# Attention scores contracted over 64 rows, alternating between the halves of the array

**Trace summary.** The page is one execution under the profiler, slowest core; times in us unless marked ns, Lnnn a source line. Parts: engine busy times, 40 slices in busy tenths (PEclk is TensorE's granted clock), DMA queues, the critical chain, the costliest instruction groups (busy, mean ns, idle before and its releaser), DMA issues. The chain is left out here.

```text
span 962.6 us, 17940 instructions
## 1 busy us (share of the span) xinstructions
PE 870.2 (90%) x5737; PEld 760.5 (79%) x5737; DVE 579.2 (60%) x1312; ACT 420.5 (44%) x959; POOL 420.9 (44%) x985
## 2 busy tenths in 40 slices
PE   5806997799999999999999998899999999997997
PEld 1406997698989898998989898798899889975554
DVE  3793645465867667584857677557645755632443
ACT  0423685445355545455344554534532543341330
POOL 1125376025453544444354445555565546563000
PEclk9855999989999999999999999999999999997997
DMA  6943001100101010000001010410110011010122
GB/s 187 299 139 44 1 0 30 39 1 1 26 1 25 0 25 0 0 25 0 25 0 25 0 25 1 70 25 0 25 25 1 24 25 25 0 26 1 49 74 74
DMA packets 35087, 32.67 MB, mean 34 GB/s; under 512 B 13896, under 2 KB 33996, under 8 KB 34994
## 3 DMA queue, kind: packets, MB, share of 16 engines
q1 hardware_dynamic: 30834, 27.59, 11.3%
q10 hardware_dynamic: 4224, 4.72, 1.4%
HBM read 25.34 MB, written 6.96 MB: 34 GB/s over the span
## 5 line engine op out<-in xcount | busy, mean ns | idle before, releaser
L704 POOL TENSOR_TENSOR root<-gram_k,powers 128x1 f32<-128x1 f32 x64 | 39.8, 622 | 244.2 <-ACT square_k L695 244.2
L1235 PE MATMUL scores<-k_t,q_diag 128*128 128x64 f32 x1024 | 120.2, 276 | 1.9 <-ACT q_diag L1042 1.9
L1235 PEld LDWEIGHTS scores<-k_t,q_diag 128*128 128x128 f32 x1024 | 118.1, 193 | 4.2 <-ACT q_diag L1042 2.8
L1064 ACT COPY prob_t<-att_ps 128x512 f32<-128x512 f32 x64 | 34.5, 589 | 150.1 <-PE att_ps L1245 150.0
L825 PE MATMUL mlp_ps<-h_parts,w_hi 128*128 128x512 f32 x288 | 91.4, 398 | 1.9 <-DVEq L758 1.9
L825 PE MATMUL att_ps<-h_parts,wqk_hi 128*128 128x512 f32 x256 | 87.7, 425 | 4.5 <-issue 4.5
L1442 PE MATMUL mlp_ps<-w_hi,g_hi 128*128 128x288 f32 x288 | 85.1, 295 | 0.0
L1444 PE MATMUL mlp_ps<-w_hi,g_lo 128*128 128x288 f32 x288 | 84.9, 295 | 0.0
L1443 PE MATMUL mlp_ps<-w_lo,g_hi 128*128 128x288 f32 x288 | 84.7, 294 | 0.0
L1399 DVE TENSOR_TENSOR g_lo<-g,g_hi 128x512 fp32r<-128x512 f32 x72 | 49.7, 713 | 46.0 <-ACT g_hi L1381 46.0
L1042 ACT COPY q_diag<-att_ps 32x512 f32<-32x512 f32 x128 | 73.8, 576 | 5.8 <-PE att_ps L825 4.6
(11 more groups left out here) (241 smaller groups left out, 2110.0 us busy)
## 6 DMA issues: line engine op xcount, KB each, us to landing
gate<-gates SPq DMA_DIRECT2D x32, 288.0 KB, 4.6
x<-in_x_dram ACTq DMA_DIRECT2D x8, 576.0 KB, 7.9
out_dram<-x SPq DMA_DIRECT2D x8, 576.0 KB, 3.0
l_room<-in_L_cond_W_dram SPq DMA_DIRECT2D x1, 2268.0 KB
ada_room<-in_L_cond_W_ada_dram SPq DMA_DIRECT2D x1, 1728.0 KB
stage<-in_L_cond_W_fc_dram SPq DMA_DIRECT2D x1, 1296.0 KB
ada_room<-in_L_cond_W_fc_dram SPq DMA_DIRECT2D x2, 576.0 KB
skew_dram<-l1t_room SPq DMA_DIRECT2D x1, 1024.0 KB, 6.8
```

The source lines that it names most:

```text
L704: pool.tensor_tensor(self.root[:], self.gram_k[:], st.powers[:, 0:1], ALU.pow)
L1235: mm = pe.matmul(scores[:, i, tok], q_diag[:, t % 2, i, s, :, :], k_t[:, t % 2, tok], start=True, stop=True)
```

**Timings so far.**

| what | before |
|---|---|
| median of 3 runs | 962.11 us (957.78 to 963.26) |
| span of the profiled execution | 962.6 us |
| TensorE matmul busy | 870.2 us (90%), 5737 matmuls |
| TensorE weight loads busy | 760.5 us (79%) |
| VectorE busy | 579.2 us (60%) |
| ScalarE busy | 420.5 us (44%) |
| GpSimd busy | 420.9 us (44%) |
| score matmuls | from 179.2 to 591.8 us of the span |

**Task.**

```python
B, L, C = 64, 64, 288; H = 16; D = 18; FF = 1152
# adaLN block, modulation from silu(c) @ W_ada + b_ada
h = modulate(layernorm(x), shift_msa, scale_msa)
q, k, v = split(h @ W_qkv + b_qkv)              # 16 heads of 18
attn = softmax(einsum('blhd,bmhd->bhlm', q * D**-0.5, k))
x = x + gate_msa * (einsum('bhlm,bmhd->blhd', attn, v) @ W_proj + b_proj)
h = modulate(layernorm(x), shift_mlp, scale_mlp)
x = x + gate_mlp * (gelu(h @ W_fc1 + b_fc1) @ W_fc2 + b_fc2)
# second block
U, _ = qr(P)                                    # P is 288 x 64
R = expm(skew(silu(cond) @ W.T + b))            # 64 x 64 for each of 64
z = x @ U;  x = x + (z @ R - z) @ U.T
```

**Change tried.** The stationary operand of a score product becomes the 64 rows of its own two heads, and so does k's; the 64 zero rows of the other pair of heads are no longer part of `q_diag`, which is half as large. The loop over the two pairs of heads becomes the inner one, so that successive products take the lower 64 rows (bank 0 of `scores`) and the upper 64 rows (bank 1) in turn. The number of products stays.

```diff
@@ take_q
                 for r in range(4):
                     rows = slice(DP * r, DP * (r + 1))
-                    cp = act.copy(q_diag[rows, t % 2, r // 2, :, r % 2, :],
+                    cp = act.copy(q_diag[rows, t % 2, :, r % 2, :],
                                   jobs.bank(at, ("q", t))[rows, :].rearrange("p (s l) -> p s l", l=L))
@@ score
-                for i in range(2):
-                    for s in range(GB):
-                        tok = slice(s * L, (s + 1) * L)
-                        mm = pe.matmul(scores[:, i, tok], q_diag[:, t % 2, i, s, :, :], k_t[:, t % 2, tok],
+                for s in range(GB):
+                    tok = slice(s * L, (s + 1) * L)
+                    for i in range(2):
+                        rows = slice(2 * DP * i, 2 * DP * (i + 1))
+                        mm = pe.matmul(scores[:, i, tok], q_diag[rows, t % 2, s, :, :], k_t[rows, t % 2, tok],
                                        start=True, stop=True)
                 mm.then_inc(scored, 1)
@@ attention_state
-    st.q_diag = m.sb("q_diag", [P, 2, 2, GB, 2, L])
+    st.q_diag = m.sb("q_diag", [P, 2, GB, 2, L])
```

**Predicted.** TensorE was taken to bound attention, busy 50.40 of 52 us a group. Full score overlap saves 60 us, of which 50 were taken: 962 - 50 = 912, raised to 918 us for possible partial overlap; 8 in 10 between 893 and 966.

**After the run.** Run time went down by 3.3%.

| | before | after |
|---|---|---|
| median | 962.43 us (957.78 to 963.26) | 928.06 us (925.65 to 934.47) |
| span of the profiled execution | 962.6 us | 927.7 us |
| ratio, 95% interval | | 0.9665 [0.9625, 0.9704] |

The kernel is faster by 3.35% as the ratio has it; the medians are 34.4 us apart. The forecast of 918 us was right in direction and 10 us too low.

A forecast was written before the change was run, and what follows sets the result against it.

The forecast's parts named there:

- score products in different halves of TensorE's rows run beside each other: Attention scores: neighbouring load-and-matmul pairs in different halves, writing different banks, could overlap; full overlap saves 60 us.
- contracting over 64 rows saves nothing by itself: Attention scores: a pair of half the rows stays latency-bound, 111 ns in the last stage against 117 ns here.
- The gross gain: Attention scores on TensorE: full overlap halves their 120.2 us, 60 us less.
- what dependencies and mode changes take back: Attention stage: waits between engines and entering and leaving the split mode leave 50 us of the 60 us gain.
- an overlap that might be only partial: Score products: partial overlap held nearly as likely as full, moving the forecast from 912 to 918 us.
- one change of mode: Score bursts: entry costs 0.1 us or so at most; 32 turns with two changes each make 3 to 6 us.
- VectorE's 36 us and ScalarE's 26 us fit in a group of 45 us: One attention group: the other engines' busy times fit beside TensorE's shortened work of 45 us.
- The strongest way to the other side: Scores: pairs issue serially at 112 to 117 ns, mode changes add 3 to 6 us: 967 us; no separate chance.

**Why the prediction was right, and where it was 10 us too low.**

**The main cause of the gain is that score products in different halves of TensorE's rows run beside each other.** Of the two parts of the change neither does it alone. With the order alternated and all 128 rows kept, the kernel took 962.67 us and a burst of 32 load-and-matmul pairs 3.68 us. With 64 rows but all products of a half in a row, a burst took 3.39 us (at the full clock) and the kernel 986.47 us. Only both together give 2.00 us a burst and 928.06 us; score matmuls went from 120.2 to 64.1 us busy while one stayed at 275 ns.

The Trainium skill, in "TensorE: Matmul & The Clock Gate", section "The mechanism", says that weight loads are pulled ahead of running matmuls when their row groups do not conflict, or when they go to the background weight buffer, and that tiles overlap in this way. The trace agrees in the outcome: 12 loads and 12 matmuls ran at least in part within 0.4 us with alternating halves, 6 matmuls within one half. Loads beside matmuls are not what is new, since within one half both were busy all 0.40 us too; what is new is the rate. The list in the same section says that matmuls keep program order in start and end. The trace does not show single starts of an overlapped burst, but the time I derived from such an order together with 0.11 us between pairs of one half (2.95 us a burst for two products in one half and two in the other) was not met: 2.05 us was measured.

**That contracting over 64 rows saves nothing by itself** was right, and too kind. The 986.47 us of the run with half rows and no alternation are 24 us above the kernel before, although its bursts at the full clock are shorter. There the granted clock fell, to a mean of 0.77 over a stretch of 15 us, and one burst took 5.17 us instead of 3.39. Over its whole profiled span the mean was 0.906, against 0.952 before. I had no term for the clock. Why half rows lead to it is not shown; what the runs show is that the fall came with bursts that use one half at a time.

**The gross gain** was sized well: full overlap was to halve the 120.2 us of the scores, 60 us, and their busy time fell by 56.1 us.

**The term that was mis-sized is what dependencies and mode changes take back: 10 us forecast, about 22 measured.** Luck hid a part of it. The 918 us also held 6 us for an overlap that might be only partial; it was full, and without those 6 us the forecast would have been 912 us, 16 too low. The 22 us have three parts that the runs show; together they make about 19, and the rest stays open.

1. The burst is entered and left more slowly: about 7 us. Measured from the start of the operation in front of a burst to the start of the one behind it, at the full clock, the four bursts of a group took 3.63, 4.80, 5.66 and 4.66 us and now take 2.15, 3.34, 4.13 and 2.97. That is 6.2 us less a group and 49 us less in eight groups, where the bursts' own busy time fell by 56. On leaving it is 0.15 us: the next operation starts 1.93 us after the burst, where 32 steps of 0.056 us make 1.78. On entering it is at most 0.10 us (1.41 instead of 1.31 us from the start of the transposes in front). The forecast had read 0.1 us or so for one change of mode and 3 to 6 us in all, which is nearly right, so that little of its 10 us was left for the next part. The Trainium skill, in "TensorEngine Tiling (Array Packing)", section "Key Properties", says that a change of the tiling mode drains the engine; the trace agrees in that there is a price, up to 0.25 us a burst, but does not show whether a drain makes it.
2. One burst in four pays almost nothing: about 10 us. The stretch of TensorE's work between the second and third pivot products of a group went from 9.75 to only 9.61 us, though its burst took 1.53 us less. That is 1.4 us a group, in the 7 groups that have the stretch. The stretch has two limits that lie close together. One is the elimination chain: ScalarE copies the pivot only after its copies of q and an exponential, 2.53 us after TensorE's pivot product in both kernels (266.51 to 269.04 before, 301.84 to 304.37 after), and then GpSimd works on. The other is the layer norm's path over ScalarE and VectorE, for which the next projection of q waits 0.86 us. With most of GpSimd's pivot arithmetic left out the new scores were still worth only 35.4 us (946.44 to 911.07), and the stretch only got 0.30 us shorter (8.57 to 8.27), since the second limit stayed. With the pivot steps moved behind the weighing of v the kernel took 931.3 us, and the 1.24 us wait came back as 1.30 us at the next pivot.
3. The clock took about 2 us of the median. Two of the four runs of the changed kernel had a mean granted clock of 0.950 and took 925.65 and 926.69 us; the others had 0.942 and 0.937 and took 929.43 and 934.47 us. At 0.950 the changed kernel misses as much clock as the kernel before did: 0.952 over 962.6 us leaves 46 us of it missing, and so does 0.950 over 924 us. In the profiled pair the clock helped in one place and hurt in another. From the first score burst to the last it took 412.6 us before and 372.6 after, 40.0 us less, but the first stretch of that (up to the first transposes of the attention output) had a clock of 0.94 before and of 1.00 after, and went from 59.33 to 50.01 us. From the last burst to the end it takes 378.3 us instead of 370.8. The same 1929 matmuls at the end, first of the kernel after, then of the kernel before:

```profile
570.40:927.70 357.30, 340.01 (x1929) 281.70 (x1929) 184.47 (x392) 132.69 (x279) 156.67 (x333) 0.95 0.12 30
```

```profile
610.60:962.60 352.00, 334.76 (x1929) 277.70 (x1929) 183.98 (x392) 132.67 (x279) 156.63 (x333) 0.97 0.12 30
```

TensorE is idle for nearly the same time in both (17.3 and 17.2 us), and 5.3 us longer busy at the lower clock, so this loss is not one of the scores' own order. Whether the change brings it about or it is a matter of where the clock happens to fall stays open.

**The step of the argument that failed**, in the second of these parts, was "VectorE's 36 us and ScalarE's 26 us fit in a group of 45 us". They do fit, by their sums. But each engine works in a fixed order, and in one of the group's stretches that order over ScalarE, GpSimd and VectorE was already as long as TensorE's work. A group came to 48.32 us at the full clock. The row that warned of it was in the profile before: a wait of TensorE for the pivot in that stretch, 7 times, 7.0 us in all.

**The strongest way to the other side**, that loads and matmuls issue one after another whatever rows they use, for 967 us, is refuted by the 12 matmuls in 0.4 us and the burst of 2.00 us.

**What to carry to other kernels.**

Lay short products that contract over at most 64 rows in both halves of the rows, and interleave them closely: here narrow rows without interleaving made the kernel 2.6% slower, and two products in a half, then two in the other, were as good as strict alternation (929.45 against 928.06 us). Count the change of mode once in and once out (up to 0.25 us here), so keep such products in long bursts. When TensorE gets shorter, size the gain stretch by stretch between the points where it meets other engines: the stretch in which it already waited, if only for 1 us, gave 0.14 us where the others gave 1.4 to 1.7.

**What I had not expected of the hardware.**

- Score bursts in one half of the rows at a time go with drops of the granted clock in the middle of dense work: a group took 54.1 or 58.4 us, where the kernel before took 52.98 at 1.00, though each burst at the full clock was 0.3 us shorter. With the halves interleaved a group took 48.32 us at the full clock, with a slower one (49.9 us) twice among the six whole periods of the changed kernel; the kernel before had one of 54.4 us among its six.
- The two halves need not alternate one by one. Four pairs in one half, then four in the other (two products and two), ran at 0.057 us a pair (a burst of 2.05 us less one matmul of 0.27, over 31 steps), nearly the 0.056 of strict alternation. Sixteen and sixteen overlapped only around the boundary, which saved 0.3 us.
